# First chunk of a fused attention and feed-forward kernel: weight splits, a normalisation and a dequantisation in other slots

**Profiler page.** How to read it: one execution, slowest core, us unless ns; L and a number is a source line. 1 busy time by engine, 2 the same in 40 slices (tenths; PEclk the granted TensorE clock), 3 DMA queues, 4 the chain that set the end, 5 groups by cost and what they waited for, 6 DMA issues and landing times.

```text
span 844.6 us, 17865 instructions
## 1 busy us (share of the span) xinstructions
PE 741.3 (88%) x5922; PEld 652.9 (77%) x5922; DVE 603.5 (71%) x1283; ACT 552.4 (65%) x1274; POOL 475.8 (56%) x451
## 2 busy tenths in 40 slices
PE   4869798899988999899897999799997999799566
PEld 3658687788977888788776988688886988689456
DVE  5686578767887678767787678876787676874444
ACT  4677477767677686767568586686668586684232
POOL 1785245765477565865467565774567564774121
PEclk9999999999999999999999999999999999999678
DMA  7442114002231023002231023101341013100100
GB/s 215 97 106 64 35 18 86 7 15 57 58 75 20 3 63 87 12 14 57 48 86 21 4 52 74 34 15 39 53 96 21 3 28 78 31 13 14 50 1 26
DMA packets 133805, 39.63 MB, mean 47 GB/s; under 512 B 117424, under 2 KB 131648, under 8 KB 133712
## 3 DMA queue, kind: packets, MB, share of 16 engines
q1 hardware_dynamic: 133712, 38.44, 20.4%
HBM read 15.11 MB, written 4.19 MB: 23 GB/s over the span
## 4 chain that ended last, share of the span: by engine, by line
PE 51%; ACT 19%; DVE 16%; issue 9%; POOL 3%; DMA 1%; ACTq 0%; DVEq 0%; POOLq 0%; SPq 0%
PE ring L594 36%; PE ps_s L557 6%; ACT turned L811 5%; ACT prob L785 4%; ACT turned L810 4%; ACT scratch L852 3%; PE ps_t L567 3%; DVE qrot L1031 3%; DVE nmax L913 3%; DVE st L958 2%; DVE xa L978 2%; DVE p_l L917 1%; ACT p_h L792 1%; POOL rstd L1194 1%; DVE xt_l L1051 1%
## 5 line engine op out<-in xcount | busy, mean ns | idle before, releaser
L1169 POOL TENSOR_TENSOR turned<-turned,cs 128x512 f32<-128x512 f32 x160 | 205.3, 1291 | 155.6 <-ACT turned L811 155.4
L785 ACT ACTIVATE prob<-ps_s,nmax 128x128 f32<-128x128 f32 x512 | 145.8, 369 | 81.5 <-DVE nmax L913 81.5
L810 ACT ACTIVATE turned<-ring 64x512 f32<-64x512 f32 x160 | 95.0, 594 | 92.2 <-PE ring L594 86.2
L1031 DVE TENSOR_TENSOR qrot<-ring,cs 128x512 f32<-128x512 f32 x128 | 88.3, 690 | 79.1 <-ACT turned L811 78.9
L557 PE MATMUL ps_s<-kall,qrot 128*128 128x128 f32 x1024 | 142.8, 283 | 0.0
L557 PEld LDWEIGHTS ps_s<-kall,qrot 128*128 128x128 f32 x1024 | 127.4, 194 | 0.5
L594 PE MATMUL ring<-xt_h,wq_h 128*128 128x512 f32 x256 | 108.5, 424 | 5.0 <-POOL wq_l L1226 3.4
L1194 POOL TENSOR_TENSOR rstd<-vareps,minus_half 128x2 f32<-128x2 f32 (+1 forms) x56 | 42.1, 751 | 119.6 <-DVE vareps L968 119.5
L1174 POOL TENSOR_TENSOR x_l<-scratch,x_h 128x512 fp32r<-128x512 f32 x56 | 71.8, 1283 | 60.2 <-DVE x_h L1063 60.2
L594 PE MATMUL ring<-xt_l,wq_h 128*128 128x512 f32 x256 | 103.1, 403 | 0.0
L594 PE MATMUL ring<-xt_h,wq_l 128*128 128x512 f32 x256 | 102.7, 401 | 0.0
(11 more groups left out here) (114 smaller groups left out, 1743.5 us busy)
## 6 DMA issues: line engine op xcount, KB each, us to landing
kall<-kall SPq DMA_DIRECT2D x160, 64.0 KB, 2.3
vwin<-vnat SPq DMA_DIRECT2D x144, 38.2 KB, 2.0
xa<-in_L_attn_x SPq DMA_DIRECT2D x8, 512.0 KB, 4.1
scratch<-in_L_attn_x SPq DMA_DIRECT2D x16, 256.0 KB, 2.8
out<-scratch SPq DMA_DIRECT2D x16, 256.0 KB, 2.1
scratch<-in_L_attn_wq SPq DMA_DIRECT2D x4, 512.0 KB, 5.7
oall<-oall SPq DMA_DIRECT2D x14, 128.0 KB, 2.4
cs<-in_tables SPq DMA_DIRECT2D x2, 512.0 KB, 7.5
```

Of the source, the lines that this page charges most:

```text
L785: e = nc.scalar.activation(prob[:, n % 2, k, :], ps_s[n % 2][:, k, :], ACT.Exp, bias=nmax[:, n % 2, k:k + 1])
L810: nc.scalar.activation(turned[0:64, n % 2, :], ps[64:128, :], ACT.Copy)
L1031: V.tensor_tensor(rotated(n), in_blocks(tile, ring[bank][:, :]), in_blocks(tile, cs[:, (half + label) % 2, 0, :]), ALU.mult).then_inc(take ...
L1169: G.tensor_tensor(turned[:, n % 2, :], turned[:, n % 2, :], cs[:, (half + label) % 2, 1, :], ALU.mult).then_inc(sin_done, 1)
```

**Starting point.**

| what | value |
|---|---|
| device time, median of 3 runs | 847.83 us (847.19 to 852.29) |
| profiled execution, its own time | 846.4 us |
| profiled execution, span | 844.6 us |
| busy: TensorE, VectorE, ScalarE, GpSimd | 741.3, 603.5, 552.4, 475.8 us |
| TensorE busy, 0 to 15 us | 3.80 us |
| TensorE busy, 21 to 42 us | 16.87 us |
| TensorE busy, 42 to 60 us | 12.67 us |
| TensorE busy, 60 to 80 us | 18.72 us |
| TensorE busy, 80 to 100 us | 14.36 us |
| TensorE busy, 100 to 120 us | 20.00 us |

**Task.**

```python
def attention(x, wq, wk, wv, wo):          # 16 query heads, 4 key heads, 128 wide; values 16 wide
    q = rope((x @ wq).reshape(B, S, 16, 128))
    k = rope((x @ wk).reshape(B, S, 4, 128))
    v = (x @ wv).reshape(B, S, 4, 16)
    # a query sees the last 64 keys up to its own, and the first 32 keys of the sequence
    scores = einsum('bhqd,bhkd->bhqk', q, repeat(k, 4)) / sqrt(128) + mask
    return einsum('bhqk,bhkd->bhqd', softmax(scores), repeat(v, 4)).reshape(B, S, 256) @ wo

def network(x1):
    w_up = ((w_up_q - 7.5) * repeat(w_up_scale, 64)).T
    x2 = relu(x1 @ w_up + b_up + x1 @ w_up_lora_a @ w_up_lora_b)
    w_down = ((w_down_q - 7.5) * repeat(w_down_scale, 64)).T
    return x2 @ w_down + b_down + x2 @ w_down_lora_a @ w_down_lora_b

x = x + layernorm(attention(layernorm(x)))
x = x + layernorm(network(layernorm(x)))
```

**Change tried.** The second quarter of the query weights (`wq1`) and the value weights are split before the first key tile, on ScalarE and VectorE; the output weights and the third quarter are split in the prologue with GpSimd making the low halves, and the last quarter in slot 0. The loads are put in that order. In the first chunk the statistics of the next chunk's x move from slot 1 to 6, the power from slot 2 to 7, the normalisation from slot 3 to 8, and the four dequantisations from slots 5, 7, 10, 12 to 4, 7, 9, 11. A memset moves from slot 2 to slot 0.

```diff
--- before.py
+++ after.py
@@ -257,17 +257,17 @@
         zeroed = sem("zeroed")
         padded = sem("factors_zeroed")
         deq_done = sem("dequantised")
-        WSEQ = ["wk", "wq0", "wv", "wq1", "wo", "wq2", "wq3"]
+        WSEQ = ["wk", "wq0", "wq1", "wv", "wo", "wq2", "wq3"]
 
         x_v = x.rearrange("b (c t p) d -> (b c) p t d", p=P, t=4)
         out_v = out.rearrange("b (c f t p) d -> (b c) f p t d", p=P, f=2, t=2)
 
 
-        BY_POOL = WSEQ[3:]
-        high_at = {0: ("wk", "wq0"), 4: ("wv",), 6: ("wq1",)}
-        low_at = {0: ("wk",), 2: ("wq0",), 4: ("wv",)}
-        low_at_pool = {8: ("wq1",)}
-        after_slot = {0: "wo", 1: "wq2", 2: "wq3"}
+        BY_POOL = WSEQ[4:]
+        high_at = {0: ("wk", "wq0"), 2: ("wq1", "wv"), 7: ("wo",), 9: ("wq2",)}
+        low_at = {0: ("wk",), 2: ("wq0", "wq1", "wv")}
+        low_at_pool = {8: ("wo",), 9: ("wq2",)}
+        after_slot = {0: "wq3"}
 
         def count(c, label, kind, n):
 
@@ -428,15 +428,16 @@
                 sp.dma_start(id32[:, :], ident32).then_inc(ld_w["ident"], 16)
                 sp.dma_start(wk_st, wk.rearrange("(k p) n -> p k n", p=P)).then_inc(ld_w["wk"], 16)
                 load_wq(0)
+                load_wq(1)
+                sp.dma_start(wv_st, wv.rearrange("(k p) n -> p k n", p=P)).then_inc(ld_w["wv"], 16)
                 load_tables(0)
-                sp.dma_start(wv_st, wv.rearrange("(k p) n -> p k n", p=P)).then_inc(ld_w["wv"], 16)
-                load_wq(1)
                 sp.dma_start(mfull[:, :], mask01).then_inc(ld_w["mask"], 16)
                 sp.dma_start(id16[:, :], ident16).then_inc(ld_w["mask"], 16)
                 sp.dma_start(mband[:, :], mask2).then_inc(ld_w["mask"], 16)
                 load_tables(1)
                 small_loads()
                 load_wq(2)
+                load_wq(3)
                 load_x(0, True)
 
             def setup_loads_late():
@@ -504,7 +505,6 @@
 
             setup_loads()
             key_pairs(0, 0, 0)
-            load_wq(3)
             first_values(0, 0)
             over_chunks(sp, body_of)
             reload_x(NC, 0)
@@ -1104,14 +1104,14 @@
                     flush(c)
                     if n == 7 and body != FIRST:
                         stats_x1(c, 1)
-                    if n == 1 and body != FINAL:
+                    if n == (6 if body == FIRST else 1) and body != FINAL:
                         stats_x(c, NEXT)
-                    if n == 3 and body != FINAL:
+                    if n == (8 if body == FIRST else 3) and body != FINAL:
                         normalise_x(c, NEXT)
-                    if body == FIRST and n in (5, 7):
-                        dequant(0, n // 2 - 2)
-                    if body == FIRST and n in (10, 12):
-                        dequant(1, n // 2 - 5)
+                    if body == FIRST and n in (4, 7):
+                        dequant(0, n // 7)
+                    if body == FIRST and n in (9, 11):
+                        dequant(1, n // 11)
                     items(c, slots[n], half, seq)
                     if n == 6 and body != FIRST:
                         stats_x1(c, 0)
@@ -1238,16 +1238,17 @@
                         for (label, (kind, k)), _, _ in slots[n - 1]:
                             if kind == "rope" and k in ON_POOL:
                                 rotate(c, label, k)
-                    if body == FIRST and n == 2:
+                    if body == FIRST and n == 0:
 
 
                         pool.wait_ge(*low_done("wo"))
+                        pool.wait_ge(v_wide, 2)
                         G.memset(scratch[:, 2048:3584], 0.0).then_inc(padded, 1)
                     if n:
                         for (label, (kind, k)), _, _ in slots[n - 1]:
                             if kind == "down" and k % 2:
                                 finish(c, label, k // 2)
-                    if n == 2 and body != FINAL:
+                    if n == (7 if body == FIRST else 2) and body != FINAL:
                         power_x(c, NEXT)
                     if n == 7 and body != FIRST:
                         power_x1(c, 1)
```

**Estimate beforehand.** In the prologue and first chunk, chains through ScalarE, GpSimd and VectorE were taken to set the pace, with TensorE not yet full. Terms +1, -5, +2.5 and -4 gave -5.5 us, so 842.3 us, range 838 to 847.

**Effect.** Change in run time: -0.91%.

The changed kernel takes 840.2 us (median of 7, 839.59 to 844.06) where the kernel before takes 847.87 us (median of 7, 846.52 to 852.29): a ratio of 0.9909 with a 95% interval of 0.9882 to 0.9936, 7.7 us less. The profiled executions differ by less, 840.5 against 844.6 us of span, because the one of before was a short one (846.4 us) and the one of after a long one (842.33 us). The traces are therefore compared slot by slot in the first chunk, where one execution repeats another to some hundredths of a microsecond, apart from an offset at its start and from where its stretches at the lower clock fall.

A forecast was written before the change was run, and what follows sets the result against it.

The forecast's parts named there:

- First softmax later by 1 us: Prologue: GpSimd has the output weights and third quarter before the last key tile's sines, so the first softmax comes later: +1 us.
- 5 us gained up to slot 4: Slots 1 to 3: one GpSimd weight split fewer in slots 1 and 2, VectorE's normalisation out of slot 3: -5 us.
- 2.5 us lost in slots 6 to 9: Statistics and normalisation come back in slots 6 to 8 on a well used VectorE, half of 5.03 us exposed: +2.5 us.
- 4 us gained at the first down-weight job: First down-weight dequantisation no longer directly before its user, which waited 3.8 us; with the slower clock after it: -4 us.
- the four terms: First chunk and prologue: +1 first softmax, -5 early slots, +2.5 normalisation, -4 down-weight dequantisation, summed to -5.5 us.
- The other way that the prediction named: VectorE bounds slots 6 to 9, normalisation costs its whole 5 us, late GpSimd sines cost 3: about 849 us.

**Why the prediction held, and which step of it did not.**

In what follows a slot starts with VectorE's maxima of that slot's scores, and VectorE's lead is how much earlier that is than in the kernel before.

The time came out inside the range, 840.2 us where 842.3 was forecast. The main cause is one move of the change: the first dequantisation of the down weights stands one slot earlier in VectorE's list (9, not 10). Before, TensorE waited 3.84 us for it at its first down-weight job and then ran part of its work at 1.2 GHz, which cost 1.63 us more. With that move alone the kernel took 841.28 us against 850.61, ratio 0.9888 (0.9859 to 0.9917); with all of the change but the two moves of down-weight dequantisations it took 847.28 against 849.44, ratio 0.9978 (0.9961 to 0.9995).

- First softmax later by 1 us, because GpSimd has two weight splits before the sines of the last key tile: right. The maxima of slots 0 and 1 started 1.02 and 1.00 us later, though TensorE's wait of 3.42 us for the split query weights was gone; it now waits 4.03 us a little later (up to 37.41 us) for the exponentials of the first softmax.
- 5 us gained up to slot 4, from fewer splits on GpSimd and no normalisation in slot 3: right, from +1.02 to -3.50 us is 4.5 us. It needs both parts. With the normalisation left in place and the rest changed slot 4 gained 1.82 us, with the normalisation moved alone 0.54, with both 3.50. What this gain is worth at the end is another matter (last point).
- 2.5 us lost in slots 6 to 9 to the normalisation on a well used VectorE: this step failed in its cause. VectorE's lead did shrink by 2.31 us between slots 4 and 10, but 1.80 of them were gone by slot 5, before the moved statistics and normalisation began. The first dequantisation of the up weights, moved from slot 5 to 4 and given no price in the prediction, took them: it ran 2.50 us there beside a busy GpSimd. With it back in slot 5 the lead was 2.87 us at slot 4 and 2.86 at slot 10 with the normalisation where the change puts it, and the kernel took 837.22 us against 850.61, ratio 0.9852 (0.9821 to 0.9883).
- 4 us gained at the first down-weight job, with the slower clock in it: the right mechanism, sized too small. Alone it gave 5.6 us in the trace (9.3 in the medians): about 4.0 us of earlier start and the rest from the stretch at 1.2 GHz that no longer follows, which costs 1.63 us in the trace of before.
- The sum took the four terms as additive. They are not. Before the first down-weight job TensorE waits for VectorE, so its own lead of 2.28 us, in the kernel with all but the down-weight moves, became a longer wait (5.33 us for 3.84), a longer stretch at 1.2 GHz followed, and slot 12 started 0.21 us later than before. In the whole change the lead of 2.68 us at slot 10 was given back by a longer wait for the transposed x (+0.96 us) and a new stretch at 1.2 GHz (+1.22 us), so that TensorE's scores of slot 12 are 6.05 us earlier where the one move alone gives 5.61.

That 842.3 came so near to 840.2 is therefore luck in part. The first three terms, +1, -5 and +2.5, made -1.5 us, and the kernel with all but the down-weight moves was 2.2 us faster in the medians, but its trace, of a long execution (850.13 us), has nothing of them left at slot 12, so where those 2.2 us were gained is not shown. The other way that the prediction named, about 849 us, does not add up either: a cost of 5 for the normalisation and of 3 for the sines, put into the same sum, give -1 and about 846.8 us. The sines cost 1.0 us, and from slot 5 to slot 10 VectorE's lead fell by 0.5 (1.70 to 1.19).

What stays open: the medians differ by 7.7 us, the traces by 5.9 us after the first chunk. Later chunks have the same instructions, but their stretches at 1.2 GHz fall in other places from execution to execution; in the pair of traces the difference was 6.5 us at the start of the fourth chunk, 5.3 at the last slot and 4.1 at the end. Whether the change shortens the later chunks on average was not isolated. The difference between the whole change (0.9909) and its first down-weight move alone (0.9888) is within the intervals. How often the key projection of the changed kernel meets the lower clock is open too, and with it how much of the gain from putting the up-weight dequantisation back is VectorE's lead: 1.23 us of it in the trace are the clock. The weight splits were not moved alone.

**What to carry to other kernels.**

Where engines work fixed lists, look first for an operation that stands directly before the wait of its user and whose inputs are ready a place earlier; moving one such operation one place forward opened no new wait here and was worth more than all the reordering around it. Ask of each such move by itself who waits for the operation: the second dequantisation had no wait to remove, and in its earlier place, ahead of work that TensorE did wait for, it cost 0.29 us. A lead gained upstream counts only if it reaches every engine that the next wait depends on, so follow the slower engine, not TensorE, from the place of the gain to the next wait. When something is moved forward, read what the other engine is doing in its new place, as the duration of one and the same operation depends on it.

**What the runs showed of the hardware.**

The same four normalising instructions (128x256 f32, one tensor read from SBUF) took 5.03, 2.35, 1.73 and 1.38 us in four kernels, while GpSimd was busy for 4.94, 1.27, 0.67 and 0.00 us of them; the four dequantising instructions took 2.50 us in slot 4 beside 1.54 us of GpSimd and 1.87 us in slot 5 beside 0.77 us. In the same stretches VectorE's multiplications that read PSUM (L1031) stayed at 0.67 to 0.69 us each. The time shows as a longer instruction, not as a wait. The Trainium skill, "SBUF — State Buffer", section "Who interferes with whom", states that a VectorE instruction in a two-port mode, which `tensor_scalar` can enter, contends with GpSimd for one pair of ports, and that whoever issues first holds the pair for its whole instruction while the other is blocked. These rows agree with contention of the two engines; how each instruction was delayed they do not show. GpSimd's busy time alone does not set it: four dequantising instructions took 1.42 us in slot 7 of the changed kernel though GpSimd was busy for 1.30 us of them, mostly with its power of a small 128x4 tile.

The wait before a job does not tell at which clock the job runs. The key projection's six matmuls took 1.51 us at 2.4 GHz after a wait of 1.80 us, 1.50 us at 2.4 GHz after one of 2.09, and 2.73 us at 1.2 GHz after one of 2.76. But in the changed kernel with statistics, power and normalisation put back into slots 1 to 3 they ran at 1.2 GHz after a wait of 2.09 us too. In the kernel with the two down-weight dequantisations moved alone TensorE's timeline was the same, to 0.02 us and a shift of 1.31, for 17 us up to that job, and there the matmuls ran at 2.4 GHz (granted clock 1.00 from 94 to 100 us, against 0.72). The lower clock put slot 12 about 1.05 us later. Elsewhere a wait of 2.37 us, before the transposes of the second softmax in the kernel before, was followed by matmuls at the lower clock (1.08 us for four transposes that take 0.60 at the full one). So these rows give no limit, and a single trace can show a cost that another execution of the same work does not have.
